# Channel norms with one averaging product a unit, and a correlation layer with two buffers and another order

**Profile.** How to read it: one execution, slowest core, us unless ns; L and a number is a source line. 1 busy time by engine, 2 the same in 40 slices (tenths; PEclk the granted TensorE clock), 3 DMA queues, 4 the chain that set the end, 5 groups by cost and what they waited for, 6 DMA issues and landing times.

```text
span 2007.9 us, 23144 instructions
## 1 busy us (share of the span) xinstructions
PE 1497.2 (75%) x7376; PEld 1126.1 (56%) x7377; DVE 997.4 (50%) x1696; ACT 601.0 (30%) x1144; POOL 342.5 (17%) x390
## 2 busy tenths in 40 slices
PE   5877574999996787866777666399549975785984
PEld 2545464999994445633343333299449962354872
DVE  3232325222223636536999996566454433346442
ACT  3233322222233464334435331211311124021222
POOL 0000001222221000000000000177125520003770
PEclk8876656999997889977788878699769987896997
DMA  8000051111112000033323331522622230201233
GB/s 300 1 0 0 0 185 46 38 37 36 35 32 92 0 1 0 0 126 113 109 89 118 105 110 56 201 84 89 222 72 71 71 121 1 57 33 54 101 98 128
DMA packets 91442, 152.22 MB, mean 76 GB/s; under 512 B 22701, under 2 KB 70510, under 8 KB 90222
## 3 DMA queue, kind: packets, MB, share of 16 engines
q1 hardware_dynamic: 74062, 107.66, 16.1%
q0 software_dynamic: 15744, 43.01, 6.6%
q10 hardware_dynamic: 1568, 0.71, 0.1%
HBM read 116.45 MB, written 34.90 MB: 75 GB/s over the span
## 4 chain that ended last, share of the span: by engine, by line
PE 54%; DVE 19%; DVEq 7%; ACT 7%; DMA 4%; issue 4%; POOL 2%; SPq 1%; ACTq 1%; POOLq 0%
PE PS L856 15%; PE PS L871 12%; DVE W L2138 7%; DVEq L2136 4%; PE PS L467 3%; PE PS L206 3%; PE PS L508 2%; PE PS L1303 2%; PE PS L843 2%; DMA W<-rows_y 2%; DVE W L2132 1%; POOL rows_y L774 1%; PE PS L2331 1%; POOL S L770 1%; DMA S<-rows_x,SOURCE 1%
## 5 line engine op out<-in xcount | busy, mean ns | idle before, releaser
L770 POOL DMA_INDIRECT S<-rows_x,SOURCE x164 | 170.9, 1042 | 1237.6 <-DVE SOURCE L1034 1173.8
L856 PE MATMUL PS<-S 128*128 128x128 f32 x2872 | 361.5, 281 | 7.6 <-DVE S L1039 5.2
L856 PEld LDWEIGHTS PS<-S 128*128 128x128 f32 x2872 | 350.9, 196 | 19.2 <-DVE S L1039 9.0
L871 PE MATMUL PS<-W,S 128*128 x1092 | 254.4, 379 | 0.0
L2029 PE MATMUL PS<-W,WS 128*128 128x512 f32 x256 | 162.4, 793 | 96.0 <-DVE W L2141 96.0
L774 POOL DMA_INDIRECT rows_y<-S,TARGET x164 | 162.6, 992 | 305.7 <-DVE S L1059 201.2
L871 PEld LDWEIGHTS PS<-W,S 128*128 128x128 f32 x1092 | 198.7, 190 | 22.6 <-issue 0.3
L1039 DVE COPY S<-PS 128x256 f32<-128x256 f32 x164 | 69.7, 425 | 262.0 <-PE PS L843 261.8
L2029 PEld LDWEIGHTS PS<-W,WS 128*128 128x128 f32 x256 | 62.4, 256 | 187.9 <-DVE W L2141 112.9
L1045 DVE COPY S<-W 128x1024 f32 (+2 forms) x164 | 124.5, 759 | 74.7 <-issue 74.5
L1144 ACT ACTIVATE S<-PS 128x512 f32<-128x512 f32 (+1 forms) x125 | 66.4, 531 | 301.3 <-PE PS L856 301.3
(11 more groups left out here) (407 smaller groups left out, 2025.0 us busy)
## 6 DMA issues: line engine op xcount, KB each, us to landing
W<-in_w SPq DMA_DIRECT2D x2, 8192.0 KB, 25.3
W<-rows_y SPq DMA_DIRECT2D x32, 512.0 KB, 7.4
W<-in_w SPq DMA_DIRECT2D x4, 4096.0 KB, 13.7
W<-rows_bc SPq DMA_DIRECT2D x32, 512.0 KB, 5.0
WS<-rows_bc SPq DMA_DIRECT2D x32, 512.0 KB, 4.1
rows_x<-S SPq DMA_DIRECT2D x16, 512.0 KB, 6.6
W<-in_w SPq DMA_DIRECT2D x2, 2048.0 KB, 18.7
S<-rows_x,SOURCE POOLq DMA_INDIRECT x164
```

The lines of the kernel that those rows point to most:

```text
L770: pool.indirect_dma_start(xc[j % DEPTH], None, k.dram["rows_x"], bass.IndirectOffsetOnAxis(k.SOURCE[:, j:j + 1], 0)).then_inc(xc_loaded[j ...
L856: mm = nc.tensor.matmul(up_block(s, f), up_w[q % ahead_w][:, ct, at_w * P:(at_w + 1) * P], xct[:, ct, :], start=memory or ct == 0, stop=me ...
L871: mm = nc.tensor.matmul(out[:, 0:CH], ht[hidden_at][:, f, :], w2[:, bass.ds(e, 1), f, :], start=f == 0, stop=f == inner - 1)
```

**Timings so far.**

| what | before |
|---|---|
| median of 3 runs | 1994.9 us (1991.52 to 1999.92) |
| the profiled execution: its time / its span | 2010.05 us / 2007.9 us |
| mean granted clock of TensorE in it | 0.838 |
| busy: TensorE products / VectorE / ScalarE | 1497.2 / 997.4 / 601.0 us |

**Computes.**

```python
def _ln_c(v, eps=1e-06):          # layers 0, 2, 6; layer 3 the same over tokens with eps 1e-5
    m = jnp.mean(v, axis=1, keepdims=True)
    s = jnp.var(v, axis=1, keepdims=True)
    return (v - m) / jnp.sqrt(s + eps)

def _L3_conv_ref(feature, conv_w, conv_b):       # feature = _ln_c(x)
    K = 5
    PAD = K // 2
    EPS = 1e-12
    b, c, h, w = feature.shape
    norm = jnp.sqrt(jnp.sum(feature * feature, axis=1, keepdims=True))
    fn = feature / jnp.maximum(norm, EPS)
    fp = jnp.pad(fn, ((0, 0), (0, 0), (PAD, PAD), (PAD, PAD)))
    corr = jnp.stack([jnp.sum(fp[:, :, r:h + r, cc:w + cc] * fn, axis=1) for cc in range(K) for r in range(K)], axis=1)
    cat = jnp.concatenate([feature, corr], axis=1)
    y = jnp.einsum('oc,bchw->bohw', conv_w, cat) + conv_b[None, :, None, None]
    return jax.nn.relu(y)
```

**Modification.** Norm: VectorE adds the two channel tiles first (`sum_unit` for the values, in `norm_centre` for the squares), so each average is one product. The values' sums of layers 2 and 6 are made at the end of the layers before them (1 and 5), unit by unit, those of layer 3 at the end of layer 2. `x` is loaded, and the result stored, by units.

Correlation: the sum of squares is taken from the norm's variance (256 times it), before scaling; with it the logarithms are made unit by unit. The divided tiles and the frames have two buffers; the scaling by the norm's rstd comes between gram copies; the 1x1 products of three units stand ahead of the wait for the masking.

```diff
     def norm_tensor(self, pe, layer, last=True):
         for u in range(UNITS + 1):
             if u < UNITS:
-                average(self.bank(u), self.X[:, :, u * UNIT:(u + 1) * UNIT]).then_inc(self.mean_ready, 1)
+                pe.wait_ge(self.summed, self.norm_nth(layer, u))
+                self.nc.tensor.matmul(self.bank(u), self.mean_m, self.XN[:, 1, u * UNIT:(u + 1) * UNIT], start=True, stop=True).then_inc(self.mean_ready, 1)
             if u >= 1:
-                pe.wait_ge(self.squared, self.norm_nth(layer, u - 1))
-                average(self.bank(UNITS + u - 1), self.SQ[(u - 1) % 2]).then_inc(self.var_ready, 1)
+                pe.wait_ge(self.squares_summed, self.norm_nth(layer, u - 1))
+                self.nc.tensor.matmul(self.bank(UNITS + u - 1), self.mean_m, self.SQ[(u - 1) % 2][:, 0, :], start=True, stop=True).then_inc(self.var_ready, 1)
...
+    def sum_unit(self, u):
+        unit = slice(u * UNIT, (u + 1) * UNIT)
+        self.nc.vector.tensor_tensor(self.XN[:, 1, unit], self.X[:, 0, unit], self.X[:, 1, unit], ALU.add).then_inc(self.summed, 1)
+
+    def norm_centre(self, dve, layer):
+        V = self.nc.vector
+        for u in range(UNITS + 1):
+            if u < UNITS:
+                units = slice(u * UNIT, (u + 1) * UNIT)
+                dve.wait_ge(self.mean_ready, self.norm_nth(layer, u))
+                V.tensor_tensor(self.XN[:, :, units], self.X[:, :, units], spread(self.bank(u), 1, CT), ALU.subtract).then_inc(self.centred, 1)
+            if u >= 1:
+                squares = self.SQ[(u - 1) % 2]
+                dve.wait_ge(self.squared, self.norm_nth(layer, u - 1))
+                V.tensor_tensor(squares[:, 0, :], squares[:, 0, :], squares[:, 1, :], ALU.add).then_inc(self.squares_summed, 1)
...
         # load, and the same way the store after each unit's last add
-            for ct in range(CT):
-                sp.dma_start(k.X[:, ct, :].rearrange("p (b n) -> p b n", n=PIX), dram["x"][:, ct]).then_inc(k.x_loaded, 16)
+            for u in range(UNITS):
+                for ct in range(CT):
+                    unit, images = slice(u * UNIT, (u + 1) * UNIT), slice(u * PAIR, (u + 1) * PAIR)
+                    sp.dma_start(k.X[:, ct, unit].rearrange("p (b n) -> p b n", n=PIX), dram["x"][:, ct, images]).then_inc(k.x_loaded[u].sem, 16)
...
         # layer_conv0, vector
+        for u in range(UNITS):
+            dve.wait_ge(k.x_loaded[u].sem, k.x_loaded[u](16 * CT))
+            k.sum_unit(u)
         nc.vector.memset(padded, 0.0)
...
         # layer_experts, vector (layer_scan_heads the same, without the condition)
                 V.tensor_tensor(x, x, k.PS[:, first_bank:first_bank + CT, :], ALU.add).then_inc(k.unit_done, 1)
+                if layer in (1, 5):
+                    dve.drain()
+                    k.sum_unit(u - 1)
...
         # layer_correlation, tensor
-        k.norm_tensor(pe, layer)
-        for u in range(UNITS):
-            pe.wait_ge(xsq_ready, u + 1)
-            for ct in range(CT):
-                mm = nc.tensor.matmul(bank(4 + u), k.ones, k.SQ[u % 2][:, ct, :], start=ct == 0, stop=ct == CT - 1)
-            mm.then_inc(ssq_ready, 1)
-        pe.wait_ge(zeroed, 1)
-        with pe.Fori(0, UNITS) as u:
+        k.norm_tensor(pe, layer, last=False)
+        for u in range(UNITS):
             pe.wait_ge(fn_ready, u + 1)
             for tt in range(TT):
                 b = tt // IT
                 for ct in range(CT):
-                    mm = nc.tensor.matmul(bank(tt)[:, 0:GRAM], fn[:, ct, tt * P:(tt + 1) * P], framed[:, ct, b, :], start=ct == 0, stop=ct == CT - 1)
+                    mm = nc.tensor.matmul(gram_bank(u, tt), fn[u % 2][:, ct, tt * P:(tt + 1) * P], framed[u % 2][:, ct, b, :], start=ct == 0, stop=ct == CT - 1)
                 mm.then_inc(gram_psum, 1)
...
+        pe.wait_ge(gram_ready, 3 * TT)
+        project(0)
+        project(1)
+        pe.wait_ge(gram_ready, TILES)
+        project(2)
+        pe.wait_ge(masked, 1)
+        turn(0)
+        turn(1)
+        finish(0)
+        turn(2)
+        finish(1)
+        turn(3)
+        finish(2)
+        pe.wait_ge(out_ready.sem, out_ready(1))
+        project(3)
+        finish(3)
...
         # layer_correlation, vector
-        V.memset(framed, 0.0).then_inc(zeroed, 1)
-        k.norm_vector(dve, layer)
+        for one in framed:
+            V.memset(one, 0.0)
+        V.memset(tiny, 1e-30)
+        dve.drain().then_inc(zeroed, 1)
+        k.norm_centre(dve, layer)
         for u in range(UNITS):
-            dve.wait_ge(ssq_ready, u + 1)
-            V.tensor_scalar(inv[:, u, :], bank(4 + u), 1e-24, None, ALU.max).then_inc(norm_ready, 1)
+            dve.wait_ge(logs_ready, u + 1)
+            V.scalar_tensor_tensor(log_sum[:, u, :], log_var[:, u, :], log_least, log_sum[:, u, :], ALU.add, ALU.max).then_inc(floored, 1)
...
+        make_fn(0)
+        make_fn(1)
+        for u in range(UNITS):
+            copy_gram(u)
+            if u + 2 < UNITS:
+                make_fn(u + 2)
+            if u < 2:
+                scale(u)
+        scale(2)
+        scale(3)
...
         # layer_correlation, scalar
-        k.norm_scalar(act, layer, k.eps6)
+        def logs(u):
+            var = k.PS[:, UNITS + u, :]
+            act.wait_ge(k.var_ready, k.norm_nth(layer, u))
+            A(log_sum[:, u, :], var, ACT.Ln, scale=float(CH), bias=tiny)
+            A(log_var[:, u, :], var, ACT.Ln, bias=k.eps6).then_inc(logs_ready, 1)
+
         for u in range(UNITS):
+            k.square_unit(act, layer, u)
             if u >= 2:
-                act.wait_ge(ssq_ready, u - 1)
-            A(k.SQ[u % 2], XN[:, :, u * UNIT:(u + 1) * UNIT], ACT.Square).then_inc(xsq_ready, 1)
-        act.wait_ge(norm_ready, UNITS)
-        A(inv, inv, ACT.Ln)
-        act.drain()
-        A(inv, inv, ACT.Exp, scale=-0.5).then_inc(inv_ready, 1)
+                if u == 2:
+                    act.wait_ge(zeroed, 1)
+                logs(u - 2)
+        for u in (2, 3):
+            logs(u)
+        for u in range(UNITS):
+            act.wait_ge(floored, u + 1)
+            A(inv[:, u, :], log_sum[:, u, :], ACT.Exp, scale=-0.5).then_inc(inv_ready, 1)
+        A(rstd, log_var, ACT.Exp, scale=-0.5).then_inc(inv_ready, 1)
```

More of the change, by code:

```diff
@@ L165, in __init__ @@
         self.b1_0 = small.take(EXPERTS, 8)
-        self.x_loaded, self.small_loaded, self.rest_loaded, self.conv0_loaded, self.store_done = (
-            sem(n) for n in ("x_loaded", "small_loaded", "rest_loaded", "conv0_loaded", "store_done"))
+        self.small_loaded, self.rest_loaded, self.conv0_loaded, self.store_done = (
+            sem(n) for n in ("small_loaded", "rest_loaded", "conv0_loaded", "store_done"))
         self.w1_loaded, self.l2c_loaded, self.l2f_loaded, self.l3_loaded = (sem(n) for n in ("w1_loaded", "l2c_loaded", "l2f_loaded", "l3_loaded"))
@@ L172, in __init__ @@
             sem(n) for n in ("mean_ready", "centred", "squared", "var_ready", "rstd_ready", "xn_ready", "xu_ready", "unit_done"))
+        self.summed, self.squares_summed = (sem(n) for n in ("summed", "squares_summed"))
         self.tiles_ready = sem("tiles_ready")
@@ L178, in __init__ @@
         self.tallies = {}
+        self.x_loaded = [Count(self, f"results_loaded{u}", 16 * CT) for u in range(UNITS)]
     def sem(self, name):
@@ L203, in norm_tensor @@
     def norm_tensor(self, pe, layer, last=True):
-        def average(out, piece):
-            for ct in range(CT):
-                mm = self.nc.tensor.matmul(out, self.mean_m, piece[:, ct, :], start=ct == 0, stop=ct == CT - 1)
-            return mm
         for u in range(UNITS + 1):
             if u < UNITS:
-                average(self.bank(u), self.X[:, :, u * UNIT:(u + 1) * UNIT]).then_inc(self.mean_ready, 1)
+                pe.wait_ge(self.summed, self.norm_nth(layer, u))
+                self.nc.tensor.matmul(self.bank(u), self.mean_m, self.XN[:, 1, u * UNIT:(u + 1) * UNIT], start=True, stop=True).then_inc(self.mean_ready, 1)
@@ L218, in norm_vector @@
     def norm_vector(self, dve, layer, between=None):
         V = self.nc.vector
-        for u in range(UNITS):
-            units = slice(u * UNIT, (u + 1) * UNIT)
-            dve.wait_ge(self.mean_ready, self.norm_nth(layer, u))
-            V.tensor_tensor(self.XN[:, :, units], self.X[:, :, units], spread(self.bank(u), 1, CT), ALU.subtract).then_inc(self.centred, 1)
+        self.norm_centre(dve, layer)
         if between:
@@ L229, in norm_vector, with square_unit @@
             V.tensor_tensor(xn, xn, spread(self.bank(UNITS + u), 1, CT), ALU.mult).then_inc(self.xn_ready, 1)
+    def square_unit(self, act, layer, u):
+        act.wait_ge(self.centred, self.norm_nth(layer, u))
+        if u >= 2:
+            act.wait_ge(self.var_ready, self.norm_nth(layer, u - 2))
+        self.nc.scalar.activation(self.SQ[u % 2], self.XN[:, :, u * UNIT:(u + 1) * UNIT], ACT.Square).then_inc(self.squared, 1)
     def norm_scalar(self, act, layer, eps, last=True):
```

(95 more changed lines are left out.)

**After the run.** The edit saved 1.1% of the run time.

The median went from 1995.2 us (10 runs, 1989.6 to 2011.1) to 1971.6 us (10 runs, 1964.8 to 1988.7): 23.6 us less, a ratio of 0.9892 with a 95% interval of 0.9865 to 0.9918. The forecast was 1941 us, 54 us less.

What follows compares the result with a forecast made beforehand. The correlation layer was taken as one long chain of waits, losing about 46 us; other norms minus 11, store minus 4, added sums plus 4 gave minus 57, taken as minus 54 for overlap: 1941 us, range 1924 to 1960.

Steps and rivals of the forecast that it cites:

- half the averaging products make a norm shorter: Norms of the other three layers: half the products, less added VectorE sums, saves about 4 us each, 11 us together.
- products can fill a wait of 7.1 us at the end of the correlation: After the last gram copy: 1x1 products fill the wait until the masking ends, 8 us less.
- its way to the other side: Last expert layer, about 220 us: clock left at 0.6, not 0.8, gives back about 74 us, about 2012 us; slower 0.02.
- Up to the first gram product: Correlation layer's start: 47.7 us fall to about 20 us, minus 27, by dropping second squaring, 16 products, one Ln/Exp pass.
- The forecast of about 20 us: Time expected from the correlation layer's start to its first gram product after the change, instead of 47.7 us.
- The gram rounds: Correlation's four gram rounds: two buffers remove TensorE's idle time, 34.1 us become about 23 us, minus 11.
- the store by units: Kernel's end: a quarter of the store is left after the last add, which lasted 8.8 us; minus 4.
- The sums behind the residual adds: Layers 1 and 5: eight added VectorE sums of about 0.6 us each, plus 4 us.
- a gain of 57 us: Whole kernel: sum of all forecast terms, minus 57 us, taken as minus 54 for what overlaps.

**Why the prediction was wrong.**

The direction was right, and the size was not: 54 us were forecast, 23.6 us measured. Two steps failed: that half the averaging products make a norm shorter, and that products can fill a wait of 7.1 us at the end of the correlation, taken as fixed. The gain that came is the correlation's (27.9 us of that layer, from the second squaring, its products and a pass of logarithms taken out, and from doubled buffers; no run took these apart) and the store's (5.4 us). The norms gave about 12 us back: with the norms of before put back into the changed kernel it took 1959.9 us instead of 1971.6 us (9.3 us less by the spans of the traces). The main cause of the missing gain is two waits in the fixed order of an engine's or a queue's own instructions: with both orders changed, and nothing else, the kernel took 1938.0 us.

**The norms, forecast at 11 us less in three layers, were slower in two of them.** The step that failed took the number of products for the length of the stage: half the products, hence about 4 us less each. From the first average to the first logarithm over all units, layer 0 went from 18.6 us in a second trace of the unchanged kernel before (11.9 to 30.6) to 22.5 us, and to 19.6 us in another trace with the same norm, layer 2 from 18.0 to 21.2 us, and only layer 3 from 17.8 to 16.8 us; in layer 6 the last variance came after 21.2 instead of 17.8 us. Before, TensorE had work nearly throughout (16.6 us of 17.8). After, each unit is a loop through two engines: VectorE subtracts (1.22 us) and sums squares (0.61 us), TensorE averages those squares (2.07 us) and then the next unit's values (1.72 us), since that average stands behind the one that waits. The order on TensorE is that of the kernel before, where the products themselves filled it. The forecast summed durations and did not walk through that order. With the four averages of the values moved ahead, and no work taken away, the kernel took 1947.8 us instead of 1971.6 us, which is the largest single share of what was missing, and the stretch took 12.6 us in layer 2 and 11.7 us in layer 3: halving the products then did save 5 to 6 us each. (In layer 6 it was 2.4 us, 15.4 instead of 17.8 us: there a table load and the first logarithms stand ahead of the last square on ScalarE.)

**The clock took part of what the halved products saved.** With 16 products instead of 32 in layer 6's norm, TensorE had idle pieces of 2 to 3 us between them, and the granted clock of the stretch was 0.58 instead of 0.87 with the old norm in the same kernel: most products ran at 1.2 GHz instead of 2.4 GHz, and two of them took up to 2.07 us instead of 1.13 us. In layer 3, where the middle products took 1.13 us in pairs, the new norm was 1.0 us faster. The Trainium skill says in "TensorE: Matmul & The Clock Gate", Part 1, that the throttled clock is the default and activity releases it; these rows agree (0.58 with the pauses, 0.87 without). The prediction had the clock as its way to the other side, but in the last expert layer, where nothing of the kind came: that layer took 221.5 us after and 221.2 us before. Layer 3 tells order and clock apart: at a granted clock of 0.80 in the changed kernel and 0.81 with the averages ahead, 16.8 and 11.7 us passed from the first average to the first logarithm, so 5.2 us are the order's alone. Between layers with the same norm the clock shows: 21.2 us in layer 2 at 0.58, 16.8 us in layer 3 at 0.80, with the products busy for 14.31 and 10.95 us. In layers 2 and 6 the clock was higher as well with the averages ahead (0.82 instead of 0.58 in layer 2), so there the two shares are not apart.

**The end of the correlation, forecast 8 us shorter, was 6.6 us longer.** The forecast saw 7.1 us between the last gram copy and the end of the masking and filled them with products. It took the 7.1 us as fixed. They belong to a loop on one DMA queue: store a unit's gram, wait until it has landed, load its shifts, then the next unit. Before, a gram round took 8 to 10 us and the loop kept up. With the rounds at about 5 us and the loop at 7 to 9 us a unit it fell behind, and the last unit's stores were issued 8.4 us after its gram was ready; the masking ended 17.1 us after the last gram copy, and TensorE, its 1x1 products done, stood idle for 7.3 us. So the 13.7 us that the gram rounds won (11 were forecast) came to 3.7 us at the masking. With the next unit stored ahead of the wait the layer took 80.8 instead of 89.2 us. Even so the forecast 8 us did not come: from the last gram copy to the last add 33.4 us passed, 35.2 us before. The masking still ended 10.3 us after the copy, and the products behind it ran in another order: before, 1x1 products stood between the groups of four products with 25 rows, and three of the four groups took 1.98 us; in the changed kernel these groups follow each other, and three of the four took 3.78 us. That the new order is the reason was not tried. The Trainium skill says in "DMA: Bandwidth & Descriptors", "Two DMAs through the same engine are not ordered", that a DMA which reads what another wrote has to be issued after a wait on the first one's completion, even on the same queue. No run here left the wait out. By that rule the wait itself has to stay, and the experiment moved work in front of it; the chain of waits shows 2.03 to 4.21 us for it in each of the later units.

**Up to the first gram product 20.7 us were won, not 27.** Of the 27.0 us that were left, the norm took 21.2 us, 3.4 us more than before; from the last variance to the first gram product 5.7 us pass, for the last logarithms, a table load, the exponentials and the first divided tiles. The forecast of about 20 us was not split between the two. With the 4 us that it took off the other norms, this one would have ended at about 14 us, and then the norm alone is the miss: with the averages ahead the first gram product came after 21.2 us.

**What held.** The gram rounds (11 us forecast, 13.7 measured), the store by units (4 forecast, 5.4 measured). The sums behind the residual adds, put at 4 us more in layers 1 and 5 together, cost half of that within these layers: from the first to the last residual add of the layer 9.1 us passed instead of 8.1 us, in both. The fourth sum of each, 0.69 us, falls behind the last add and so into the next layer.

The layers' changes, taken against the second trace of the unchanged kernel before, add up to -25.9 us, near the -23.6 us of the medians. Against the first trace they would be -40.6 us; 15 us of that is layer 0, where one unit took between 48.7 and 57.6 us in different executions of the same instructions.

**What to carry to other kernels.**

Before a gain is summed, walk each engine's and each queue's own order once through the shortened stage: an instruction that waits holds back all behind it, ready or not, and a loop that kept pace with a slow stage becomes its limit when the stage gets faster. Here two such orders hid about 34 us of a gain of 57 us (1971.6 to 1938.0 us). A trace of a single execution can be off by more than the effect in question; a second one of the unchanged kernel shows which layers move by themselves.

**What the runs showed of the hardware.**

Fewer products need not be a shorter stage on TensorE: 16 products with pauses of 2 to 3 us were busy 14.4 us of a stretch of 21.2 us at a granted clock of 0.58, 32 nearly without pauses 16.9 us of 17.9 us at 0.87. At the end of the correlation the clock fell to 0.50 with TensorE idle for no more than 0.60 and 0.34 us, after products with 25 output columns and with 25 rows; what in these took the clock was not tried. The windows of the kernel with the next unit's gram stored ahead of the wait (stretch, length, busy time of PE, PEld, DVE, ACT, POOL, granted clock, DMA share, GB/s):

```profile
1723.50:1728.00 4.50, 3.59 (x17) 1.82 (x17) 1.80 (x3) 0.51 (x1) 0.00 (x0) 1.00 0.00 0
1728.00:1732.00 4.00, 4.00 (x8) 1.38 (x8) 0.68 (x1) 1.37 (x4) 0.00 (x0) 0.54 0.00 0
1732.00:1736.00 4.00, 4.00 (x7) 1.21 (x5) 2.95 (x3) 0.64 (x2) 0.00 (x0) 0.50 0.00 0
```
